# Attention steps of four heads of one batch, with the other stages laid into them

## What was changed

A step now has four heads of one batch instead of two heads of both, so steps 0 to 7 are batch 0 and steps 8 to 15 are batch 1; the sizes of all instructions of a step stay the same. Ahead of the steps stand only the Q and K projections of batch 0 (8 tiles). The eight V tiles and the eight Q and K tiles of batch 1, called fillers here, stand between the units of steps 0 to 10, half a tile at a time. The output projection, layer norms and int8 layer of the four token tiles of batch 0 stand in steps 14 to 17 (16 and 17 are the two slots without new scores) and behind them. The four tiles of batch 1 come at the end, as all eight did before. The loop is written out in all engines. The square root and VectorE's reciprocal of each layer norm become a logarithm and an exponential on ScalarE. The transposed maxima go to a corner of a score bank, and the bank that this frees holds the fillers and batch 0's token tiles.

```diff
+NT = T // P
 GH = 2
-NG = H // GH
-S4 = GH * B
-GM = P // (GH * HD)
+GP = 2
+S4 = GH * GP
+NS = H * B // S4
...
-V_BETWEEN = {0: 0, 3: 1, 5: 2}, {2: 3}
-V_BANK = (6, 7, 6, 6)
...
+FILL_A = {0: 0, 1: 2, 2: 4, 3: 6, 4: 8, 5: 9, 6: 11, 7: 12, 8: 13, 9: 14, 10: 15}
+FILL_B = {0: 1, 1: 3, 2: 5, 3: 7, 5: 10}
+FIRST = [0, 1, 4, 5, 2, 3, 6, 7]
+TAIL = {14 + t: t for t in range(KC)}
...
+def place(k):
+    return k // 8, k // 4 % 2, k % 4
+def qk_tile(f):
+    return (f // 4, f % 4) if f < 8 else (f % 2, (f - 8) // 2)
...
+        mt = slot[2][:, 0, 384:448].bitcast(BF16)
+        first_bank = [slot[t // 2][:, t % 2, :] for t in range(6)] + [pv[:, :], side[:, :]]
+        rows = [side[:, :]] * 4 + first_bank[0:4]
+        turned = [side[:, :].bitcast(BF16)] * 4 + [slot[2][:, 0, :].bitcast(BF16)] * 4
+        y2 = [side[:, :]] * 4 + [slot[2][:, 1, :], side[:, :]] * 2
...
+            for k in range(1, NS + 3):
+                g = k // 4 - 2
+                if k % 4 == 0 and g >= 0:
+                    send(g)
+                if 3 <= k < NS - 1:
+                    stage(k + 1)
+                if k % 4 == 3 and k >= 7 and k < NS:
+                    move_sums(k // 4 - 1)
+                if k <= NS:
+                    set_rows(k - 1)
+                if k % 4 == 0 and g >= 0:
+                    spread(g)
+                if k >= 4:
+                    move_out(k - 4)
...
+            def fill(f, half):
+                if half == 0:
+                    if f < 2:
+                        pe.wait_ge(parts_done, 8 - f)
+                    elif f <= 6:
+                        pe.wait_ge(v_done, f - 1)
+                    elif f <= 8:
+                        pe.wait_ge(v_done, f)
+                    else:
+                        pe.wait_ge(parts_done, f)
+                    if f in (0, 4):
+                        pe.wait_ge(split_done, EARLY + f)
+                w, b, t = (2, f // KC, f % KC) if f < 8 else (qk_tile(f)[0], 1, qk_tile(f)[1])
+                for k in (2 * half, 2 * half + 1):
+                    mm = product(bank_of(f), w, b, t, k, f >= 8, k == 0, k == KC - 1)
+                if half == 1:
+                    mm.then_inc(v_ready if f < 8 else qk_ready, 1)
...
+            for k in range(KC):
+                pe.wait_ge(split_done, 2 * k + 2)
+                for t in range(KC):
+                    mm = product(first_bank[t], 0, 0, t, k, True, k == 0, k == KC - 1)
+                    if k == KC - 1:
+                        mm.then_inc(qk_ready, 1)
+            pe.wait_ge(split_done, 12)
+            for t in range(KC):
                 for k in range(KC):
-                    pe.wait_ge(split_done, first_chunk[blk](k))
-                    for t in range(4):
-                        if k == 0 and blk == 2:
-                            pe.wait_ge(parts_done, t + 1)
-                        project(blk, k, t, banks[4 * (blk % 2) + t])
-            for blk in (3, 4):
-                pe.wait_ge(split_done, first_chunk[blk](KC - 1))
-                for t in range(4):
-                    pe.wait_ge(parts_done, 4 * (blk - 2) + t + 1)
-                    for k in range(KC):
-                        project(blk, k, t, banks[4 * (blk % 2) + t])
-            def project_v(t):
-                if t < 2:
-                    pe.wait_ge(parts_done, 15 + t)
-                else:
-                    pe.wait_ge(v_done, 5 if t == 2 else 7)
-                for k in range(KC):
-                    project(5, k, t, banks[V_BANK[t]])
+                    mm = product(first_bank[KC + t], 1, 0, t, k, True, k == 0, k == KC - 1)
+                mm.then_inc(qk_ready, 1)
...
+            def early_proj(t, half):
+                if half == 0:
+                    pe.wait_ge(attn_done, KC)
+                    pe.wait_ge(wo_done, KC)
+                    wait_pos(pe, z_done, t)
+                    wait_pos(pe, y_done, t - 1)
+                    if t == 0:
+                        pe.wait_ge(parts_done, 16)
+                out_proj(t, 2 * half, 2 * half + 2)
+            pe.wait_ge(consts_done, 7)
+            for k in range(NS + 2):
+                for u in range(UNITS):
+                    if k < NS:
+                        scores(k, u)
+                    if k in FILL_A and u < 2:
+                        fill(FILL_A[k], u)
+                    if k in FILL_B and u in (3, 4):
+                        fill(FILL_B[k], u - 3)
+                    if u == 0 and k >= NS:
+                        transposes(k - NS)
+                    if k >= 3 and u in PV_BETWEEN:
+                        values(k - 3, PV_BETWEEN[u])
+                    if k >= 2:
+                        scores_t(k - 2, u)
+                    if k == 1 and u == 2:
+                        pe.wait_ge(max_done, UNITS + 2)
+                        max_rows(0)
+                    if k >= NS and u == 2:
+                        int_layer(k - NS)
+                    if k in TAIL and u >= 4:
+                        early_proj(TAIL[k], u - 4)
+            for j in range(KC):
+                values(NS - 1, j, last=KC - 1)
+            pe.wait_ge(exp_done, UNITS * NS)
+            pe.wait_ge(attn_done, KC + 2)
+            transposes(2)
+            out_proj(4, 0, 2)
+            int_layer(2)
+            out_proj(5, 0, 2)
+            transposes(3)
+            out_proj(6, 0, 2)
+            int_layer(3)
+            out_proj(7, 0, 2)
+            pe.wait_ge(attn_done, KC + 3)
+            for t in range(KC, NT):
+                out_proj(t, 2, 3)
+            pe.wait_ge(attn_done, KC + 4)
+            for t in range(KC, NT):
+                out_proj(t, 3, 4)
...
-                nc.scalar.activation(stat[:, 2, t:t + 1], stat[:, 1, t:t + 1], ACT.Sqrt, bias=consts[:, 0:1],
-                                     scale=1.0 / D).then_inc(std_done, 1)
+                nc.scalar.activation(stat[:, 1, t:t + 1], stat[:, 1, t:t + 1], ACT.Ln, bias=consts[:, 0:1],
+                                     scale=1.0 / D).then_inc(ln_done, 1)
+                act.wait_ge(ln_done, t + 1)
+                nc.scalar.activation(stat[:, 2, t:t + 1], stat[:, 1, t:t + 1], ACT.Exp, scale=-0.5).then_inc(rstd_done, 1)
...
+            copy_rows(0)
+            for k in range(2, NS + 2):
+                exps(k - 2, 0)
+                if k > 14:
+                    first(k - 15)
+                exps(k - 2, 1)
+                if k >= NS:
+                    copy_T(k - NS)
+                exps(k - 2, 2)
+                if k <= NS:
+                    copy_rows(k - 1)
+                if FILL_A.get(k, 0) >= 8:
+                    next_part(FILL_A[k])
+                if k in (12, 13, 17):
+                    attn_hi((k - 9) // 8, (k - 9) % 8 // 4 * 2 if k != 12 else 0)
+                exps(k - 2, 3)
+                if k > 14:
+                    quant(k - 15)
+                if k in (12, 13, 17):
+                    attn_hi((k - 9) // 8, (k - 9) % 8 // 4 * 2 + 1 if k != 12 else 1)
+                exps(k - 2, 4)
+                if FILL_B.get(k, 0) >= 8:
+                    next_part(FILL_B[k])
+                if k in (12, 13):
+                    out_weights(2 * (k - 12))
+                exps(k - 2, 5)
+                if k in (12, 13):
+                    out_weights(2 * (k - 12) + 1)
+                if k >= NS:
+                    second(k - NS)
+                if k >= 3:
+                    copy_pv(k - 3)
...
+            for k in range(NS + 2):
+                wait_pos(dve, negsplit, min(k - 1, NS - 1))
+                for u in range(UNITS):
+                    if k < NS:
+                        maxima(k, u)
+                    if u == 1:
+                        if k > 14:
+                            measured(k - 15)
+                    if u < 2 and k in (9, 13, 17):
+                        scaled((k - 9) // 8, (k - 9) % 8 // 4 * 2 + u)
+                    if u == 2 and FILL_A.get(k, 8) < 8:
+                        values(FILL_A[k])
+                    if u == 3:
+                        if FILL_A.get(k, 0) >= 8:
+                            part(FILL_A[k], *qk_tile(FILL_A[k]), bank_of(FILL_A[k]))
+                        if k >= NS:
+                            summed(k - NS)
+                    if u >= 4 and k in (12, 13, 17):
+                        attn_lo((k - 9) // 8, ((k - 9) % 8 // 4 * 2 if k != 12 else 0) + u - 4)
+                    if u == 5:
+                        if FILL_B.get(k, 8) < 8:
+                            values(FILL_B[k])
+                        if FILL_B.get(k, 0) >= 8:
+                            part(FILL_B[k], *qk_tile(FILL_B[k]), bank_of(FILL_B[k]))
+                        if k > 14:
+                            whole(k - 15)
+                        if k in TAIL:
+                            residual(TAIL[k])
+                            minus_mean(TAIL[k])
+                if k % 4 == 3 and 7 <= k < NS:
+                    reciprocals(k // 4 - 1)
+            measured(3)
+            summed(2)
```

(197 more changed lines are left out.)

674 lines of the change are left out of this document (256 added, 418 removed).

## What the kernel has to compute

```python
x = L0_attn_x                                  # B = 2, L = 512, D = 512, H = 32 heads of 16
q, k, v = x @ Wq.T + bq, x @ Wk.T + bk, x @ Wv.T + bv    # each split into 32 heads
scores = einsum('bhqd,bhkd->bhqk', q, k) / sqrt(16)
att = softmax(where(causal, scores, -inf))
a = einsum('bhqk,bhkd->bhqd', att, v) @ Wo.T + bo
x = layernorm(x + a)
# per token: int8 quantization, int8 product, dequantization
x_scale = max(amax(abs(x)), 1e-8) / 127
x_q = clip(round(x / x_scale), -128, 127)
y = (x_q @ weight_q.T) * x_scale * weight_scale + bias
out = layernorm(x + y)
```

## Where the time went without the edit

| what | value |
|---|---|
| time, median of 3 runs | 288.19 us (286.49 to 295.4) |
| the profiled execution, its own time | 287.08 us |
| its span in the profile | 285.3 us |
| TensorE (PE) busy | 246.4 us, 86% |
| VectorE (DVE) busy | 186.6 us, 65% |
| ScalarE (ACT) busy | 157.8 us, 55% |
| GpSimd (POOL) busy | 96.7 us, 34% |
| mean granted clock of TensorE | 0.895 |

### One profiled run, no edit

One profiled execution on the slowest core, in us unless ns is written; L12 is line 12 of the kernel. 1 busy time (PEld: TensorE's weight loads), 2 busy tenths in 40 slices (PEclk: granted clock), 3 DMA queues, 4 the chain that ended last, 5 costly groups with the idle time before them and its releaser, 6 DMA issues.

```text
span 285.3 us, 5730 instructions
## 1 busy us (share of the span) xinstructions
PE 246.4 (86%) x1998; PEld 150.6 (53%) x2000; DVE 186.6 (65%) x284; ACT 157.8 (55%) x238; POOL 96.7 (34%) x187
## 2 busy tenths in 40 slices
PE   2999999989979999997999989899789946894651
PEld 1888888867746454454555544445234834662120
DVE  2456733326797677786778779667954248889983
ACT  5348754100026577766768767657589215576462
POOL 5000000300134244545244454424633771334641
PEclk9999999999975899999999999989859997599555
DMA  6665004480042465664577666665159140001022
GB/s 200 210 214 150 0 0 96 96 140 0 2 96 52 87 132 120 119 111 88 104 132 131 129 124 177 150 110 168 32 165 301 45 147 1 0 37 40 37 83 102
DMA packets 15746, 29.47 MB, mean 103 GB/s; under 512 B 3696, under 2 KB 4976, under 8 KB 15728
## 3 DMA queue, kind: packets, MB, share of 16 engines
q1 hardware_dynamic: 15728, 29.24, 43.2%
HBM read 11.80 MB, written 2.23 MB: 49 GB/s over the span
## 4 chain that ended last, share of the span: by engine, by line
PE 62%; DVE 15%; DMA 8%; SPq 6%; ACT 5%; issue 3%; POOL 1%; DVEq 0%; POOLq 0%
PE slot L372 16%; PE pv L453 14%; PE slot L437 10%; PE slot L412 8%; PE pv L372 5%; DVE z L869 3%; ACT probs L588 3%; PE mt L372 3%; PE slot L500 2%; DMA kr<-slots_k 2%; PE slot L420 2%; DMA outsum<-recips 2%; DVE y L860 2%; DVE negmax L736 2%; DMA qr<-negrows 2%
## 5 line engine op out<-in xcount | busy, mean ns | idle before, releaser
L736 DVE TENSOR_REDUCE negmax<-slot 128x2 f32<-128x1024 f32 (+2 forms) x96 | 97.4, 1044 | 31.2 <-PE slot L420 31.2
L588 ACT ACTIVATE probs<-slot 128x1024 f32<-128x1024 f32 (+1 forms) x96 | 84.3, 884 | 44.3 <-PE slot L437 44.0
L974 POOL TENSOR_SCALAR_AFFINE_SELECT probs<-probs 128x512 f32<-128x512 f32 x64 | 41.3, 646 | 71.0 <-ACT probs L588 71.0
L453 PE MATMUL pv<-probs,v_ring 128*32 128x128 f32 (+3 forms) x512 | 51.4, 479 | 1.5 <-ACT pv_sb L610 0.9
L437 PE MATMUL slot<-qr,kr 51*128 51x512 f32 (+3 forms) x256 | 48.3, 420 | 4.1 <-DMA qr<-negrows 2.7
L412 PE MATMUL slot<-kr,qr 48*128 48x512 f32 (+3 forms) x256 | 47.3, 391 | 2.5 <-DMA kr<-slots_k 0.9
L437 PEld LDWEIGHTS slot<-qr,kr 51*128 51x128 f32 x256 | 23.6, 202 | 39.9 <-DVE negmax L736 20.8
L412 PEld LDWEIGHTS slot<-kr,qr 48*128 48x128 f32 x256 | 25.7, 196 | 11.2 <-ACT probs L588 7.6
L420 PE MATMUL slot<-mask,picks 64*128 64x64 bf16 x512 | 31.0, 201 | 0.0
L372 PE MATMUL slot<-x_hi,w_hi 128*128 128x512 f32 x48 | 19.8, 413 | 5.5 <-DVE x_lo L697 5.5
L420 PEld LDWEIGHTS slot<-mask,picks 64*128 64x128 bf16 x512 | 15.7, 100 | 13.7 <-issue 9.0
(11 more groups left out here) (129 smaller groups left out, 367.6 us busy)
## 6 DMA issues: line engine op xcount, KB each, us to landing
qr<-slots_q SPq DMA_DIRECT2D x32, 192.0 KB, 4.2
kr<-slots_k SPq DMA_DIRECT2D x32, 192.0 KB, 4.5
raw<-in_xT SPq DMA_DIRECT2D x8, 256.0 KB, 4.0
outsum<-pv_sb SPq DMA_DIRECT2D x32, 64.0 KB, 3.9
outsum<-recips SPq DMA_DIRECT2D x8, 256.0 KB
xb<-in_x SPq DMA_DIRECT2D x1, 2048.0 KB, 10.2
out<-res SPq DMA_DIRECT2D x8, 256.0 KB, 2.0
raw<-in_WqT SPq DMA_DIRECT2D x4, 256.0 KB, 3.7
```

What stands on the lines that cost most here:

```text
L453: mm = nc.tensor.matmul(pv[32 * q:32 * q + 32, j * P:L], v_ring[r2][:, b * KC + j, 32 * hh:32 * hh + 32], probs[r2][:, off + s * w:off + ( ...
L588: nc.scalar.activation(o, a, ACT.Exp, scale=HD ** -0.5).then_inc(exp_done, 1)
L736: nc.vector.tensor_reduce(o, a, AX.X, ALU.max, negate=True).then_inc(max_done, 1)
L974: nc.gpsimd.affine_select(out=v, in_=v, compare_op=ALU.is_ge, fill=0.0, base=0, pattern=[[0, S4], [1, P]], channel_multiplier=-1).then_inc ...
```

## A guess before measuring

TensorE was taken to bound the kernel up to the attention's end: 34 us head, then steps of 137 + 43.5 + 6, to 220.5; plus 16 and 30, span 267, about 269 us of time. Predicted 270 us, range 260 to 281.

## Timing with the edit

Run time went up by 22.8%.

| | before | after |
|---|---|---|
| time, median | 290.76 us (286.49 to 295.4, 4 runs) | 353.13 us (351.82 to 360.45, 4 runs) |
| span of the profiled execution | 285.3 us | 350.5 us |
| PE busy | 246.4 us | 266.5 us |
| DVE busy | 186.6 us | 177.2 us |
| ACT busy | 157.8 us | 199.4 us |

The ratio of the times is 1.2277, with a 95% interval of 1.2185 to 1.2369; it leaves the slower state of the chip out, so it is not quite the quotient of the medians. The kernel became 23% slower, where 270 us were forecast.

The account below looks back on a forecast made before the run.

Parts of the forecast that it names:

- head: Ahead of step 0: TensorE start at 5.5 us, eight projected tiles about 25.5, staging DMAs some 3; 34 us.
- attention steps: Attention stage after the head: own work 137 us, fillers 43.5 and early token tiles 6, ending near 220.
- what follows: Behind the attention: last sums' way through HBM 16 us, then 30 us for four token tiles.
- a way to the other side: Layer norms: logarithm and exponential alternate activation tables, 1.28 us per load, 41 us in all; time about 290 us.
- half of it on the path: Layer norms' table loads: of 16 x 2.6 = 41 us, half would lengthen the kernel; time about 290 us.
- the steps' own work: Attention steps without fillers: 137 us, from 144.7 before, fillers standing where early steps wait.
- the 16 fillers: Projected tiles laid into the attention steps: 2.72 us each on TensorE, about 43.5 us in all.
- four token tiles carried into the last steps: Late attention steps: the early token tiles' matmuls beyond what fits into the drain add 6 us.
- The gain behind the steps: Last stage: four token tiles instead of eight save 21 of 51.3 us, leaving 30; the HBM way stays 16.

## Afterwards

### Why the prediction was wrong

**The main cause.** The change computes 1 / sqrt(variance) as exp(-0.5 ln(variance)) on ScalarE, and here every logarithm and every exponential that follows it loads an activation table: 32 loads of 1283 ns, 41.1 us, where the kernel before had two loads in all. With the logarithm replaced by Identity, all else equal, the changed kernel took 315.8 us and not 353.1; of the 65.2 us by which its span had grown, 37.7 were gone. The same pair put alone into the kernel before, with nothing of the new order, made it 28.0 us slower (316.5 against 288.5). So the pair costs 10 to 12% of the time, with the new order or without it. The Trainium skill's page "ScalarE: Activation LUTs", section "Table sets: the hidden batching unit", says that a logarithm and then an exponential take one load, since one set holds both. This trace differs, with 32 loads for 32 such instructions, and the measurement decides. Its rule to batch by set holds: the 16 square roots of the kernel before stood behind the last exponential and took one load together.

**The terms that failed.** The forecast added 34 us of head, 186.5 of attention steps and 46 of what follows to a span of about 267; the span measured 350.5, some 84 more. Two terms failed. The table loads had no term in this sum: they were named only as a way to the other side, and measured 37.7 us. The attention steps were mis-sized by 42.7 us: without table loads they took 229.2. What is left is 3.2 us behind the steps and 0.4 in the head.

**The table loads were named and mis-sized.** The prediction gave them as two per layer norm, 41 us of ScalarE, "half of it on the path", about 290 us, and a chance of 7% for slower by over 2%. The 41 us are exact. The half was wrong: 37.7 us were on the path. In the last stage the first two layer norms start 3.84 us apart with loads and 1.28 without, and the 22 loads there cost 20.3 of the 28.2 us that they last. Inside the steps the loads stand in the same queue as the attention's exponentials, and ten of them, 12.8 us, moved its end by 17.4. With the square root put back, nine loads were left in the steps and the attention ended 13.9 us later than with none. The chance was too low as well: the kernel before had one load where its activations went from exponentials to square roots, and nothing in its trace spoke for one table for logarithm and exponential. And even the 290 us leave out the error in the steps.

**The head was right.** The first scores came at 34.4 us, where 34 were forecast, against 62.4 before.

**The steps were mis-sized.** The forecast took the steps' own work as 137 us, less than the 144.7 before, because the projections laid into them (the fillers) would fill waits; to this came 43.5 for the 16 fillers and 6 for four token tiles carried into the last steps. Without table loads the 42.7 us over this sum of 186.5 can be laid out by the traces:

- 10.3 us: the own work did not shrink. Before, the stage to the last copy of the attention's output took 158.2 us, 147.3 without its four fillers (the forecast's cut lay 2.6 us earlier). The waits that fillers were to fill were small: TensorE was idle for 9.8 us of the whole stage.
- 11.2 us: the carried token tiles. From the first row maximum of step 14 to the last copy it took 54.0 us, 36.8 before: 17.2 more, and not 6. With all work of these tiles moved behind the steps, the attention ended 15.5 us earlier.
- 6.1 us: step 5, which has two fillers of Q or K. From its first row maximum to that of step 6 it took 19.6 us, where the 8.0 of before and 5.44 for two fillers would be 13.4. TensorE waited 2.6 us for the evacuation of the filler before the next and 0.6 for another (2.6 and 1.0 with the table loads in place), and its clock was at the lower level for 6.8 us behind the first of these waits.
- 4.5 us: step 12, measured in the same way, took 13.1 us and not 8.5. Ahead of step 13 TensorE waited 4.3 us for the staged heads (4.7 with the table loads in place), where it had waited 0.9 before. On the chain stand there the reciprocals of the sums, then their transfer, and behind it in the same queue the staging transfers, the last of which took 8.6 us.
- 5.3 us: six steps with one filler, 0.9 each. One in the middle took 11.59 us, where 7.98 and 2.72 would be 10.70. The two halves of the filler take 1.59 + 1.58 = 3.17 us on the chain, 0.45 over 2.72, and TensorE waits 0.56 us for an exponential that stands behind the filler's evacuation on ScalarE; the step before has no such wait. With a third of the filler's matmuls the step took 9.75 us, 1.84 less for eight matmuls, so the matmuls themselves were priced rightly.
- The rest, some 5 us, is open. The clock can be only a small part of it: TensorE was at its lower level for 33.4 us of this stage and for 27.3 before.

The first two are measured against the kernel before, and the second is borne out by an experiment; the waits in the next three are read from the traces, and no run takes them away one by one.

**The gain behind the steps was right in kind.** From the attention's end to the end of the kernel it was 64.7 us before, 46 forecast, 49.2 without the loads, and 69.5 with them. Carrying four tiles gained 11.5 us in all (315.8 against 327.3 with them behind the steps). So without the loads the change still loses 27.5 us of span: it gains 28.0 at the head and 15.5 at the end, and gives back 71.0 in the steps (229.2 against 158.2), of which only 10.88 x 3 = 32.6 are the twelve projected tiles more that the steps now hold.

### What to carry to other kernels

Before a function of ScalarE is exchanged for a pair, count the table loads in the compiled kernel or the trace: an alternation of two functions may load at every instruction, and if it stands in the queue that feeds the critical path, nearly all of it counts (37.7 of 41.1 us here). Work that moves into a stage whose busiest engine is at 94% is not hidden there, and the stage's own work does not shrink by it: price it at its full matmul time plus its evacuations, and check for each evacuation what stands behind it in the queues of the engines that do it. Two pieces of such work in one step may wait for each other: here the second projection of a step waited 2.6 us for the evacuation of the first.

### What was not expected of the hardware

A table load took 1283 ns, and the next instruction started 1.30 us after the load's start (310.07 to 311.37), so a switch cost 1.3 us in this stage. The Trainium skill's page "ScalarE: Activation LUTs", section "What ACT_TABLE_LOAD costs", gives the same 1283 ns and about 1380 ns of drain beside it. The load agrees; no such drain is seen in these rows.

Less work on TensorE in the early steps came with a lower clock. Of the projections laid into the attention's steps, one run computed 4 matmuls each and one all 12, both without table loads. With 4, the window from 34.4 to 75 us ran at 0.51 of the full 2.4 GHz, against 0.92 with 12, though TensorE was busy in 40.5 of the 40.6 us (39.6 with 12), and the first four steps took 45.8 us against 47.5. All four executions with 4 matmuls had a mean clock of 0.78 to 0.81, those with 12 had 0.86 to 0.91. The granted clock had been full up to the wait of 4.7 us ahead of step 0, fell during it and stayed low until 73.9 us; in the other run a wait of 4.2 us stood there, and the clock was full again from 40.5 us on. On the chip of the run with 4 matmuls, two other runs with all 12 had it back at 37.3 and 38.6 us. What kept it low in one and not in the other is not settled by these runs.
